# Box attention with its first norms and features in one block, and expert biases between the expert steps

## The chip, the cores and the metric

The kernel runs on one core of a Trainium2 chip. The metric is the device time of one execution in microseconds. The core has five engines that follow their own instruction streams and meet at semaphores: PE (TensorE, matmuls), DVE (VectorE), ACT (ScalarE), POOL (GpSimd) and SP (SyncE, which only issues loads here; ACT issues a few too).

## What is computed

Four layers of attention and feed-forward work are applied in turn to `x`, 32 sequences of 64 rows of 128 values. The change touches the first attention (box attention) and the feed-forward parts of the first two layers. Cut to these:

```
x = x + L0_xattn(layernorm(x), ctx, boxes)          # box attention, 16 heads of 64
x = x + L0_ffn(layernorm(x))                        # 8 experts, top 1, hidden 512
x = x + L1_xattn(...); x = x + L1_ffn(layernorm(x)) # 8 experts, top 1, hidden 128
...                                                 # two more layers

L0_xattn: g = relu(sin/cos features of box pairs @ Wg.T + bg)
          q, k, v = queries @ Wq.T + bq, ctx @ Wk.T + bk, ctx @ Wv.T + bv
          p = softmax(log(clip(g, 1e-6)) + q k.T / 8);  return (p v) @ Wo.T + bo
expert e: y = gelu(x @ w1[e] + b1[e]) @ w2[e] + b2[e];  out += weight[e] * y
```

The features of a pair of boxes are sines and cosines of 100 log of their distance and of the ratios of their sizes.

## The kernel before

The 2048 rows lie in SBUF as 16 tiles of 128 rows, in 4 groups of 4 tiles (`GRP` = 512 rows). One tile of two sequences is a unit of box attention. Each stage is an `nc.Block()`, in which every engine has its own program; the next block starts when all engines have ended the last.

**box_start (line 244)** is the first block. SP loads everything: box ends and rows, boxes, the four groups of `x`, the context, the weights. PE spreads sums of box corners over the partitions (L344, eight matmuls with 4 rows of contraction), ACT copies them to `near` (L297). DVE computes the size features (L361 to L387), the first unit's distance features (`geo.compare` L210 to L214, `geo.reduce` L229 to L235), lays the size waves (L398, L406, L409), and norms all four groups of `x`. A norm (class `Norm`) is: centre (DVE, L122 and L124), square (ACT, L131), variance (DVE, L136 and L139), root (POOL, L145), scale (DVE, L151), turn (PE, L160), keep (ACT, L167). POOL also lays `spread` (L330).

**box_attention (line 436)** opens a second block, which loops over the steps i = -1 to 16. A step of PE has, in this order: the scores of unit i (`compare`, L692), the weighted values of unit i-1 (L706), the projections of keys and queries of unit i+1 (L497), of values of unit i (L544), the output projection of unit i-1 (L552), a norm's turn, half of the box weights of unit i+1 (`relate`, L507 and L509), the turns of p of unit i (L565), the other half. DVE has: row maximum (L580), shift (L583), the biases on kT and qT (L575), then four steps on p (L599 product with g, L602 sum, L604, L606), the values' bias (L610), the output addition (L615), and the norm and geometry steps for later units. ACT has oT (L713), exp (L652), a norm's square, relu of the first half (L641), pT (L660), relu of the second half, sine (L241) and log (L219), with a table load wherever the function changes. `x + bo` is one DVE instruction over all tiles at step -1. In this loop the norms of groups 0 to 2 for the next stage are laid: centre at steps 4, 8, 12, square, variance and scale one step later, turn and keep two steps later.

**gelu_experts (line 1920)** is one block for each of the two feed-forward parts. For every group, PE runs `hidden(g, e)` and `outputs(g, e-1)` for e = 0 to 7 (L1945, L1953), ACT the gelu (L1988), DVE the weighted additions (L2018). After group 0, `routing.biases` multiplies the routing weights with the experts' biases `b2` for all four groups: turns of the weights (PE, L1887), copies (ACT, L1903), matmuls with 8 rows (PE, L1895), additions (DVE, L1911). Group 1 starts behind it.

Of the kernel before, what the change touches and what calls it, by code (L numbers as in the profile page):

```python
# [17 lines left out]
ALU = mybir.AluOpType  # L18
# [3 lines left out]
P = 128  # L22
# [29 lines left out]
    o_scaled o_turned qkv_proj bias_added bias_halved ctx_ready differed f_ready g_proj g_ready gate_ready gated gelu_ready  # L52
# [191 lines left out]
def box_start(k, t, ps, norm, geo):  # L244

    nc, sig = k.nc, k.sig
    near, sizes = geo.near_j, t["sizes"]
    with ExitStack() as ctx:
        sb = lambda n, shape: k.sb(ctx, "bf_" + n, shape)
        logs, turns, angles, waves = sb("logs", [P, S]), sb("turns", [P, 2, S]), sb("angles", [P, 2, S]), sb("waves", [P, 2, S])  # L250
        own, other = sb("own", [P, H, S]), sb("other", [P, H, S])
        flat = lambda a: a[:].rearrange("p w j -> p (w j)")
        count = [0]

        def landed(eng, *which):
            for name in which:
                eng.wait_ge(k.loaded[name].sem, k.loaded[name].count)

        with nc.Block() as block:

            @block.sync
            def _(sp):
                load, d = loader(k), k.dram
                load(sp, "ends", t["ends"][:], d["box_ends"])
                load(sp, "rows", t["rows"][:], d["box_rows"])
                for half in range(2):
                    load(sp, "boxes", t["bi"][half * S:half * S + S], d["boxes_col"])
                for half in range(2):
                    rows = slice(half * S, half * S + S)
                    load(sp, "near_weights", t["wg_near"][rows], d["L0_wg_near"][half].partition_broadcast(S))  # L270
                for g in range(NG):
                    rows = slice(g * TPG, (g + 1) * TPG)
                    load(sp, f"x{g}", k.x[:, rows, :], d["x"].rearrange("(t p) d -> p t d", p=P)[:, rows, :])
                load(sp, "size_weights", t["own_seq"][:], d["own_seq"])
                load(sp, "size_weights", t["wg_size"][:], d["L0_wg_size"])
                load(sp, "l0k", k.ctxT[:], d["ctxT"])
                for n in ("wk", "bk"):
                    load(sp, "l0k", t[n][:], d["L0_" + n])
# [49 lines left out]
            def _(pool):  # L328
# [6 lines left out]
                for n in range(NG):  # L335
                    norm.root(pool, n)
# [2106 lines left out]
```

## Time and profile before

| | |
|---|---|
| time, three runs | 2660.81 us median (2659.33 to 2668.29) |
| profiled execution | 2667.84 us, span 2666.0 us |
| PE, DVE, ACT, POOL busy in the span | 91%, 69%, 63%, 40% |
| box_start | from 0 to 40.8 us |
| box attention's loop | to 315 us |
| L0's bias stretch | 380.88 to 391.66 us |
| L1's bias stretch | 631.65 to 641.53 us |

Most of the span (from some 1000 us on) is the last feed-forward part, which the change does not touch. A timeline row has the start, the duration, the engine, the line, what is written and read, and the idle time of the engine just before it with what ended it. `PEclk` is TensorE's granted clock as a share of 2.4 GHz.

### The profile page before, as it was taken

The numbers are of one execution on the slowest core, as the hardware profiler recorded it, in microseconds if no ns is written. First come the engines' busy times: TensorE is split into PE (matmuls) and PEld (weight loads), VectorE is DVE, ScalarE is ACT, GpSimd is POOL, SyncE is SP. The second block draws the span as 40 slices with busy tenths as digits, with TensorE's granted clock in tenths as the row PEclk, the third lists the DMA queues.
The fourth block names the chain that finished last, engine by engine and source line by source line (L and its number), as shares of the span: only waits on it lengthen the run. The fifth ranks groups of instructions, "written<-read, shape, count | busy, mean of one in ns | idle before, by whom it ended". The sixth has DMA issues, their size and how long they took to land.

```text
span 2666.0 us, 60525 instructions
## 1 busy us (share of the span) xinstructions
PE 2426.3 (91%) x25552; PEld 1654.5 (62%) x25552; DVE 1834.2 (69%) x2644; ACT 1668.9 (63%) x2097; POOL 1076.6 (40%) x634
## 2 busy tenths in 40 slices
PE   5999899988778999689999999999999999999986
PEld 4999767766555556455665665665665665665653
DVE  6899512245775444678888888888888888888862
ACT  3666434333323112378888888888888888888873
POOL 1000000000000000277676667766767766767750
PEclk9999899998877999899999999999999999999998
DMA  4000110002000000000000001000100010000000
GB/s 141 2 2 2 45 29 1 1 1 74 1 1 1 1 0 1 17 2 2 2 11 26 10 2 35 10 2 2 35 10 2 2 35 10 1 2 2 2 6 12
DMA packets 36188, 36.02 MB, mean 14 GB/s; under 512 B 8500, under 2 KB 31692, under 8 KB 35020
## 3 DMA queue, kind: packets, MB, share of 16 engines
q1 hardware_dynamic: 35192, 32.04, 4.0%
q8 instruction: 204, 3.34, 0.5%
q14 instruction: 64, 0.52, 0.1%
q10 hardware_dynamic: 728, 0.11, 0.0%
HBM read 31.09 MB, written 1.05 MB: 12 GB/s over the span
## 4 chain that ended last, share of the span: by engine, by line
POOL 30%; issue 26%; PE 1%; POOLq 0%; ACT 0%; DVE 0%
POOL lt_rotated L1523 15%; POOL lt_scaled L1529 7%; POOL lt_p L1547 7%; POOL lt_xs L1539 1%; PE lt_psC L1444 1%; PE lt_psC L1452 0%; POOLq L1528 0%; PE lt_psC L1416 0%; ACT lt_gl L1598 0%; DVE lt_hT L1707 0%; POOLq L1522 0%; POOLq L1311 0%; PE lt_psD L1405 0%; PE lt_psC L1461 0%; DVE x_rows L1768 0%
## 5 line engine op out<-in xcount | busy, mean ns | idle before, releaser
L1529 POOL TENSOR_TENSOR lt_scaled<-lt_rotated,lt_norms 128x1024 f32<-128x1024 f32 x192 | 371.6, 1957 | 338.4 <-ACT lt_norms L1592 338.4
L1523 POOL TENSOR_TENSOR lt_rotated<-lt_straight,lt_crossed 128x1024 f32<-128x1024 f32 x192 | 451.3, 2372 | 25.9 <-DVE lt_crossed L1691 24.7
L145 POOL TENSOR_TENSOR ln_rstd<-ln_var,minus_half_sb 128x4 f32<-128x4 f32 x32 | 34.6, 1083 | 906.0 <-DVE ln_var L139 906.0
L1547 POOL TENSOR_TENSOR lt_p<-lt_p,lt_rsum 128x1024 f32<-128x1024 f32 x96 | 182.7, 1903 | 107.6 <-DVE lt_rsum L1748 107.6
L1697 DVE TENSOR_REDUCE lt_norm_sums<-lt_squares 128x32 f32<-128x2048 f32 x96 | 218.6, 2277 | 0.0
L2018 DVE SCALAR_TENSOR_TENSOR x_rows<-psY,route_weights,x_rows 128x128 f32<-128x128 f32 x256 | 72.1, 345 | 194.6 <-PE psY L1953 193.7
L1352 PE MATMUL lt_psA<-bank,lt_xs 128*128 128x512 f32 x384 | 194.3, 629 | 4.3 <-issue 2.2
L1988 ACT ACTIVATE hT<-psH,w_l_b 128x512 f32<-128x512 f32 x160 | 108.9, 688 | 141.2 <-PE psH L1945 138.0
L1369 PE MATMUL lt_psD<-bank,lt_xs 128*128 128x512 f32 x384 | 180.6, 593 | 2.4 <-DVE lt_p L1737 2.4
L1734 DVE TENSOR_REDUCE lt_rmax<-lt_psD 128x16 f32<-128x1024 f32 x96 | 117.6, 1225 | 93.2 <-PE lt_psD L692 93.2
L1352 PE MATMUL lt_psB<-bank,lt_xs 128*128 128x512 f32 x384 | 181.2, 594 | 0.4 <-issue 0.4
L1746 DVE TENSOR_REDUCE lt_rsum<-lt_p 128x16 f32<-128x1024 f32 x96 | 116.8, 1217 | 87.5 <-ACT lt_p L1633 87.5
L1416 PE MATMUL lt_psC<-lt_oT,bank 128*128 128x256 f32 x768 | 173.8, 379 | 0.9 <-ACT lt_gl L1598 0.9
L1444 PE MATMUL lt_psC<-lt_xn,lt_w 128*128 128x512 f32 (+1 forms) x288 | 145.2, 629 | 14.9 <-ACT lt_xn L1624 4.3
L1416 PEld LDWEIGHTS lt_psC<-lt_oT,bank 128*128 128x128 f32 x768 | 142.2, 190 | 19.0 <-issue 1.7
L1581 ACT COPY lt_oT<-lt_psC 128x1024 f32<-128x1024 f32 x96 | 96.4, 1004 | 90.1 <-PE lt_psC L706 90.1
L1574 ACT COPY lt_qT<-lt_psA 128x1024 f32<-128x1024 f32 x96 | 96.8, 1008 | 64.9 <-PE lt_psA L1398 63.8
L706 PE MATMUL lt_psC<-lt_pT,lt_v 64*64 64x64 f32 x6144 | 111.6, 220 | 23.4 <-ACT lt_rstd L1612 16.7
L1398 PEld LDWEIGHTS lt_psA<-ident_sb,lt_scaled 128*128 128x128 f32 x768 | 89.4, 141 | 69.6 <-issue 57.4
L1352 PEld LDWEIGHTS lt_psB<-bank,lt_xs 128*128 128x128 f32 x384 | 73.5, 192 | 94.0 <-issue 94.0
L1369 PEld LDWEIGHTS lt_psD<-bank,lt_xs 128*128 128x128 f32 x384 | 72.8, 190 | 93.5 <-issue 90.9
L1953 PEld LDWEIGHTS psY<-bank,hT 128*128 128x128 f32 x1024 | 121.5, 196 | 12.9 <-issue 12.9
(323 smaller groups left out, 5741.9 us busy)
## 6 DMA issues: line engine op xcount, KB each, us to landing
bank<-in_L_Wqkv SPq DMA_DIRECT2D x6, 1536.0 KB, 8.1
bank<-in_L_Wo SPq DMA_DIRECT2D x6, 512.0 KB, 9.7
bank<-in_L_ffn_w SPq DMA_DIRECT2D x1, 2048.0 KB
lt_w<-in_L_W SPq DMA_DIRECT2D x6, 341.0 KB
w_l_W<-in_L_ffn_W SPq DMA_DIRECT2D x3, 512.0 KB, 5.2
x_rows<-in_x SPq DMA_DIRECT2D x4, 256.0 KB, 4.0
ctxT_sb<-in_ctxT SPq DMA_DIRECT2D x1, 1024.0 KB, 5.8
w_l_w<-in_L_ffn_W SPq DMA_DIRECT2D x2, 512.0 KB
```

Of the source, the lines that this page charges most:

```text
L706: last = nc.tensor.matmul(ps[h2 * S:h2 * S + S, to:to + S], v[rows, at:at + S], pT[rows, of_p:of_p + S], start=True, stop=True)
L1352: last = nc.tensor.matmul(ps[:, c * GRP:(c + 1) * GRP], seen_by(n), wqkv[l % 2][:, at:at + GRP], start=True, stop=True)
L1369: last = nc.tensor.matmul(psD[:, c * GRP:(c + 1) * GRP], seen_by(n), wqkv[layer_of(n) % 2][:, at:at + GRP], start=True, stop=True)
L1416: last = nc.tensor.matmul(psC[:, GRP:GRP + 2 * P], wo[g // NG % 2][:, h, :], oT[pair % 2][:, h, :], start=(h == 0), stop=(h == HP - 1))
L1444: last = nc.tensor.matmul(psC[0:rows, which * GRP:(which + 1) * GRP], w1[l % 2][:, at:at + rows], xn[:], start=True, stop=True)
L1523: nc.gpsimd.tensor_tensor(rotated[:, which, :], straight[:, which, :], crossed[:, which, :], ALU.add).then_inc(sig("qk_rotated").sem, 1)
L1529: nc.gpsimd.tensor_tensor(v3(scaled[:, which, :], H), v3(rotated[:, which, :], H), cols(norms[:, which * H:(which + 1) * H]), ALU.mult).th ...
L1547: nc.gpsimd.tensor_tensor(v3(p[:], H), v3(p[:], H), cols(rsum[:]), ALU.mult).then_inc(sig("p_ready").sem, 1)
L1697: nc.vector.tensor_reduce(norm_sums[:, :, 0], squares[:].rearrange("p w (h e) -> p (w h) e", h=H), AX.X, ALU.add).then_inc(sig("norms_summ ...
L1734: nc.vector.tensor_reduce(rmax[:], v3(psD[:], H), AX.X, ALU.max).then_inc(sig("max_ready").sem, 1)
L1746: nc.vector.tensor_reduce(rsum[:], v3(p[:], H), AX.X, ALU.add).then_inc(sig("sum_ready").sem, 1)
L1953: last = nc.tensor.matmul(psY[:, e % 2, t * P:(t + 1) * P], hT[:, e % 2, m, t * P:(t + 1) * P], w2[:, e, m, :], start=(m == 0), stop=(m == ...
```

## The change

The block of `box_start` goes; its work becomes a class `Features`, whose parts each engine's program in box attention's block runs first. The loads are put in another order: x group 0 is third, the context is loaded in two parts, and the other groups of x stand behind the weights.

Only group 0's norm is made ahead of the loop. The norms of groups 1 to 3 join those in the loop: `norm_step` now has centres at steps 0, 1, 2, 4, 8, 12. The variance moves on DVE from behind the output addition to a place ahead of the product of p; the square stays behind exp on ACT.

PE runs two spread sums, group 0's turn, then step -1: the first projections, the other six spread sums (through psC, two buffers), and unit 0's scores. DVE lays kT and qT of unit 0 inside the features, ahead of the size waves.

The values' bias is no longer added to v. Since the rows of p sum to one, `bv @ Wo` is computed once (`fold_bias`, eight matmuls at step 0 ahead of the queries' projection, then one matmul that spreads the row) and added to `bo`. v is copied out of PSUM by ACT, behind exp, instead of added by DVE. The sum `bo` is added to x group 0 by DVE at step 2 and to groups 1 to 3 by POOL.

In both feed-forward parts the bias stretch is cut in four: in group 0, at e = 4 to 7, PE turns one group's weights behind `outputs(e-1)`, and lays the biases of the group before.

DVE's step, with the variance at its new place and the values' bias gone:

```diff
-                    if is_unit(i + 1):
-                        dve.wait_ge(*sig("k_proj").got(i + 2))
...
+                    if i >= 0 and is_unit(i + 1):
+                        add_k_bias(i + 1)
+                        add_q_bias(i + 1)
+                    if norm_step(i, 1) is not None:
+                        norm.variance(dve, norm_step(i, 1))
                     if is_unit(i):
 
                         dve.wait_ge(*sig("p_exp").got(i + 1))
...
-                        nc.vector.tensor_tensor(v[:], psB[:], bv[:], ALU.add).then_inc(sig("v_ready").sem, 1)
```

ACT's step, behind exp, and ACT's start:

```diff
                     if norm_step(i, 1) is not None:
                         norm.square(act, norm_step(i, 1))
+                    if is_unit(i):
+                        act.wait_ge(*sig("v_proj").got(i + 1))
+                        act.wait_ge(*sig("o_ready").got(i))
+                        nc.scalar.copy(v[:], psB[:]).then_inc(sig("v_ready").sem, 1)
...
+        norm.square(act, 0)
+        spread(0)
+        spread(1)
+        geo.log(act, 0)
+        norm.keep(act, 0, 0, tiles_of(psC[:, GRP:2 * GRP]))
...
+        geo.sine(act, 0)
+        spread(2)
+        spread(3)
+        geo.log(act, 1)
+        for n in range(4, 8):
+            spread(n)
```

DVE's and POOL's start:

```diff
+        norm.scale(dve, 0)
+        dve.wait_ge(*sig("near_ready").got(2))
+        geo.compare(dve, 0)
...
+        geo.reduce(dve, 0)
+        self.landed(dve, "l0k", "l0q")
+        add_k_bias(0)
+        add_q_bias(0)
...
+        nc.vector.tensor_tensor(sizes[:], own[:], other[:], ALU.add).then_inc(sig("waves_laid").sem, 1)
+        geo.compare(dve, 1)
...
+        pool.wait_ge(*sig("halves_set").got(1))
+        norm.root(pool, 0)
+        self.landed(pool, "near_weights", "eye2")
+        nc.gpsimd.tensor_tensor(t["spread"][:].rearrange("p c h i -> p (c h) i"),
```

PE's step -1 and the places of the norms:

```diff
+            starts = (None, 0, 1, 2, TPG, 2 * TPG, 3 * TPG)
+            return starts.index(i - after) if i - after in starts else None
...
+                    if i == -1:
+                        for n in range(2, 8):
+                            first.spread_sums(pe, n, psC)
```

The expert stages, PE, ACT and DVE:

```diff
+                        if g == 0 and e >= 4:
+                            routing.turn_weights(pe, e - 4)
+                        if g == 0 and e >= 5:
+                            routing.weigh_biases(pe, e - 5)
...
+                    if g == 0:
+                        routing.weigh_biases(pe, NG - 1)
...
+                        if g == 0 and e >= 4:
+                            routing.copy_weights(act, e - 4)
...
+                        if g == 0 and e >= 4:
+                            dve.wait_ge(*sig("y_added").got(e + 1))
+                            routing.add_biases(dve, e - 4)
```

## Rows read from the trace of the kernel before

**Rows 1.** The page, busy time, share of the span and instructions of each engine
```profile
PE 2426.3 (91%) x25552; PEld 1654.5 (62%) x25552; DVE 1834.2 (69%) x2644; ACT 1668.9 (63%) x2097; POOL 1076.6 (40%) x634
```

**Rows 2.** Timeline, the start: start, duration, engine, line, operation, idle time before
```profile
3.89 14.02 PE L344 MATMUL bf_ps<-bf_rows,bf_pick 4*128 4x512 f32 x16 [3.89 <-DMA bf_rows<-in_box_rows]
...
40.81 3.75 PE L497 MATMUL l_psB<-ctxT_sb,l_wk 128*128 128x128 f32 x16 [1.08 <-PEq L259]
...
47.79 1.16 PE L692 MATMUL l_psD<-l_kT,l_qT 64*64 64x64 f32 x64 [1.36 <-issue]
...
54.55 1.14 ACT L641 ACTIVATE l_g<-l_psA,l_bg 128x128 f32<-128x128 f32 x4 [1.54 <-PE l_psA L509]
```

**Rows 3.** The page, DMA issues: count, KB each, median us to landing
```profile
x_rows<-in_x SPq DMA_DIRECT2D x4, 256.0 KB, 4.0
```

**Rows 4.** Groups of instructions, 0 to 40 us: count, busy, mean ns
```profile
L124 DVE SCALAR_TENSOR_TENSOR ln_xc<-ln_sum,x_rows 128x512 f32<-128x512 f32 x4 | 2.8, 692 | 0.1
```

**Rows 5.** Timeline, POOL's spread of weights and DVE's features
```profile
6.49 3.62 POOL L330 TENSOR_TENSOR l_spread<-bf_wg_near,eye_sb 128x2048 f32<-128x2048 f32 x1 [6.05 <-DMA bf_wg_near<-in_L_wg_near]
...
8.39 2.00 DVE L210 TENSOR_TENSOR l_logs<-l_sum_i,l_near 128x256 f32<-128x256 f32 x1 [2.29 <-ACT l_near L297]
...
17.83 0.42 DVE L210 TENSOR_TENSOR l_logs<-l_sum_i,l_near 128x256 f32<-128x256 f32 x1
...
19.21 0.29 DVE L214 TENSOR_SCALAR l_logs<-l_logs 128x256 f32<-128x256 f32 x1
...
21.66 2.29 DVE L398 TENSOR_TENSOR l_waves_j<-bf_waves,bf_own_seq 128x2048 f32<-128x2048 f32 x1
```

**Rows 6.** Timeline, PE in unit 0: turns of p, then unit 1's scores
```profile
65.63 1.97 PE L565 MATMUL l_psD<-ident_sb,l_p 128*128 128x128 f32 x8 [3.11 <-DVE l_p L606]
...
70.69 1.16 PE L692 MATMUL l_psD<-l_kT,l_qT 64*64 64x64 f32 x64
```

**Rows 7.** Timeline, unit 2, a steady one
```profile
86.49 1.16 PE L692 MATMUL l_psD<-l_kT,l_qT 64*64 64x64 f32 x64
...
93.42 1.06 ACT L652 ACTIVATE l_p<-l_p 128x1024 f32<-128x1024 f32 x1
...
94.51 1.22 DVE L599 SCALAR_TENSOR_TENSOR l_p<-l_g,l_p 128x1024 f32<-128x1024 f32 x1 [0.87 <-ACT l_p L652]
...
98.59 1.09 PE L565 MATMUL l_psD<-ident_sb,l_p 128*128 128x128 f32 x8
98.59 1.14 ACT L641 ACTIVATE l_g<-l_psA,l_bg 128x128 f32<-128x128 f32 x4 [4.12 <-PE l_psA L509]
```

**Rows 8.** Timeline, unit 5, which has a norm's square and variance
```profile
140.82 1.98 PE L544 MATMUL l_psB<-l_wv,ctxT_sb 128*128 128x512 f32 x4 [1.05 <-DVE l_kT L575]
...
141.77 0.61 ACT L131 ACTIVATE ln_sq<-ln_xc 128x512 f32<-128x512 f32 x1
...
147.17 0.68 DVE L136 TENSOR_REDUCE ln_var<-ln_sq 128x4 f32<-128x512 f32 x1
...
148.13 1.05 POOL L145 TENSOR_TENSOR ln_rstd<-ln_var,minus_half_sb 128x4 f32<-128x4 f32 x1 [110.30 <-DVE ln_var L139]
```

**Rows 9.** Timeline, L0's bias stretch and group 1's start
```profile
380.88 0.60 PE L1887 MATMUL route_psT<-ident_sb,route_weights 128*8 128x128 f32 x4
...
382.68 1.15 PE L1895 MATMUL route_psB<-w_l_b,route_wT 8*128 8x128 f32 x8
...
391.66 9.36 PE L1945 MATMUL psH<-xnT,bank 128*128 128x512 f32 x16
```

**Rows 10.** Timeline, L1's bias stretch, group 1's and group 2's start
```profile
631.65 0.60 PE L1887 MATMUL route_psT<-ident_sb,route_weights 128*8 128x128 f32 x4
...
641.53 3.78 PE L1945 MATMUL psH<-xnT,w_l_w 128*128 128x512 f32 x4
...
658.86 1.88 PE L1945 MATMUL psH<-xnT,w_l_w 128*128 128x512 f32 x4
```

**Rows 11.** Busy time by stretch; after POOL's the granted clock, DMA share, GB/s
```profile
385.00:395.00 10.00, 9.13 (x32) 6.11 (x32) 2.08 (x3) 1.26 (x2) 0.00 (x0) 0.55 0.00 0
```

More of the change, by code:

```diff
@@ new lines, in spread_sums, with then @@
+    def spread_sums(self, pe, n, ps):
+        k, t, sig = self.k, self.t, self.k.sig
+        c, at = n % 2, n // 2 * GRP
+        if n > 3:
+            pe.wait_ge(*sig("near_ready").got(n - 1))
+        k.nc.tensor.matmul(ps[:, c * GRP:(c + 1) * GRP], t["pick"][:, c, :], t["rows"][:, at:at + GRP],
+                           start=True, stop=True).then_inc(sig("sums_spread").sem, 1)
+    def then(self, dve, ins):
+        ins.then_inc(self.k.sig("box_step").sem, 1)
+        self.steps += 1
+        dve.wait_ge(*self.k.sig("box_step").got(self.steps))
@@ L469, in norm_step, with norms_turned @@
         def norm_step(i, after):
-            n = (i - after - TPG) // TPG
-            return n if (i - after) % TPG == 0 and 0 <= n < NG - 1 else None
+            starts = (None, 0, 1, 2, TPG, 2 * TPG, 3 * TPG)
+            return starts.index(i - after) if i - after in starts else None
+        def norms_turned(i):
+            return 1 + sum(norm_step(j, 2) is not None for j in range(i))
         def schedule(step):
@@ L1899, in turn_weights @@
-    def turn_weights(self, act):
-        nc, sig = self.k.nc, self.k.sig
-        for g in range(NG):
-            act.wait_ge(*sig("w_turned").got(g + 1))
-            nc.scalar.copy(self.wT[:, g * GRP:(g + 1) * GRP], self.psT[:]).then_inc(sig("wT_ready").sem, 1)
-    def add_biases(self, dve):
+        pe.wait_ge(*sig("wT_ready").got(g))
+        for t in range(TPG):
+            last = nc.tensor.transpose(self.psT[:, t * P:(t + 1) * P], self.weights[:, g * TPG + t, :], self.k.ident[:])
+        last.then_inc(sig("w_turned").sem, 1)
@@ new lines, in weigh_biases, with copy_weights @@
+    def weigh_biases(self, pe, g):
+        nc, sig = self.k.nc, self.k.sig
+        pe.wait_ge(*sig("wT_ready").got(g + 1))
+        pe.wait_ge(*sig("bias_added").got(g))
+        for t in range(TPG):
+            at = g * GRP + t * P
+            last = nc.tensor.matmul(self.psB[:, t * P:(t + 1) * P], self.wT[:, at:at + P], self.b2[:], start=True, stop=True)
+        last.then_inc(sig("y_biased").sem, 1)
+    def copy_weights(self, act, g):
+        nc, sig = self.k.nc, self.k.sig
+        act.wait_ge(*sig("w_turned").got(g + 1))
+        nc.scalar.copy(self.wT[:, g * GRP:(g + 1) * GRP], self.psT[:]).then_inc(sig("wT_ready").sem, 1)
```

668 lines of the change are left out of this document (318 added, 350 removed).

## The prediction

> **What bounds the kernel now.** I read the share of each engine first: TensorE (PE) is busy for 91% of the span [rows 1], so what counts is where PE stands still or runs at half pace in the stages that the change touches. There are three such places: the first 54 us [rows 2], and the two stretches at 381 and 632 us in which the expert biases are laid [rows 9, 10]. The timeline of the start [rows 2] shows that PE has only the spread sums (16 records in 14.02 us) and four groups of transposes before the keys' projection at 40.81. Unit 0's scores start at 47.79, and ACT's second relu of that unit at 54.55; from there on the units run. In the steady loop a unit takes 15.80 us (scores at 70.69 and 86.49 [rows 6, 7]). There two chains end together: PE's own work up to the turns of p, and ACT's chain (relu, sine, log, oT, exp, which starts at 93.42 and takes 1.06) followed by DVE's four steps on p, which start at 94.51. At 98.59 PE turns p with no idle time ahead of it [rows 7]. So a microsecond less on DVE earns nothing there, and a microsecond more between exp and p is paid in full.
>
> **Start.** The second block's work no longer waits for all four norms; it waits for group 0's. I walk the new order with old durations. x0 becomes SP's third load; a load of x lands 4.0 us after its issue [rows 3], so about 5.6. Then two steps of centre at 0.69 [rows 4] (7.0), the square 0.6 and the variance with its handover 0.96 (8.6), the root 1.05 [rows 8] (9.6). Here POOL's 3.62 us spread of the weights is free to start too. In the row at 8.39 a DVE step with two SBUF operands took 2.00 us beside that POOL instruction, 0.42 when alone [rows 5]; so I add all of 3.6 to the scale (0.7) and to compare(0) (17.83 to 19.50, 1.7) [rows 5]: 15.6. Then ACT's log, taken as 0.4, and the keep, taken as 0.6 like the square of the same size [rows 8]: 16.6. From the keys' projection to the scores was 7.0 [rows 2], so qT stands at 23.5. Now DVE lays the waves, 2.29 [rows 5], and three steps of half that size (1.2 each), then compare(1), 1.7: 31.1. ACT's log 0.4 and the fifth copy 0.6 release PE's last two spread sums, which stand in its program ahead of unit 0's scores; at the slow pace of the first (two records each, 14.02 over 16 [rows 2]) they take 3.5: the scores start at 35.6 and not 47.79, 12.2 earlier. PE stood idle for some 5 us just ahead, so it restarts at half pace, as the turns at 65.63 did (1.97 against 1.09 [rows 6, 7]); I take 1.2 for that (0 to 2). **Gain 11.0**, with bounds of 8 (x0 or a POOL lock 3 us later) and 15 (sums at full pace, no lock).
>
> **Unit 0.** fold_bias adds 16 records to PE, some 1.9 us by the equal count of the keys' projection in the loop (half of 3.75, since that row ran slow [rows 2]). It is covered by the 3.11 us that PE waits for p there [rows 6]; without that cover it costs 1.9. The shorter wait leaves the clock up: from the turns at 65.63 to the scores at 70.69 it was 5.1 us, in unit 2 only 3.7 (98.59 to 102.29, 15.8 after 86.49 [rows 7]). **Gain 1.4** (0 to 1.4).
>
> **The loop.** The v eviction goes from DVE to ACT, after exp: ACT has 4.12 us idle ahead of the next relu [rows 7] and the copy takes about 1.0, so nothing (were that idle time gone, 1.0 x 16). DVE loses 16 steps and the large bo addition, some 20 us, and by the tie above earns nothing. But the variance now stands on DVE ahead of p's product, and it waits for the square, which ACT does after exp. Square 0.61 less the 0.1 that it overlaps exp, plus the variance's 0.85 to 0.96 [rows 8]: p comes 1.3 us late in units 1, 2, 3, 5, 9 and 13. **Loss 7.9** (0 if some slack were left, 9 with the handover). Before, a norm's DVE work made PE wait 1.05 for kT in units 5, 9 and 13 [rows 8]; with 1.2 us less on DVE per unit that is gone: **gain 3.2**. Three more norms are turned in the loop, two of them beneath the late p, one in the open: **loss 0.4**. Units 1 and 2 have a variance, a scale and a centre at once, and DVE reaches the next row maximum late; the nearest row is that wait of 1.05, twice; most is hidden by the late p, so I take **loss 0.7** (0 to 2.1). POOL's three bias additions (half the size of a 128x1024 step) and the roots read SBUF beside DVE's product of p; by the row at 8.39 each can hold DVE for its length of about 1.0. The first meets the centre, the others only the end of the reduction: **loss 1.3** (0 to 3).
>
> **Trainium skill.** The row shows 2.00 for a 0.42 us step beside POOL [rows 5]. The Trainium skill, page "SBUF — State Buffer", section "Who interferes with whom", says that GpSimd and VectorE share one port pair under an exclusive lock, held for a whole instruction, and that a VectorE step with two SBUF inputs is one that takes part. The trace agrees at that row; what the lock would do in full is the third rival.
>
> **The expert stages.** In L0 PE starts the bias stretch at 380.88 and group 1 at 391.66, 10.8 us; the granted clock fell meanwhile (0.55 in 385 to 395 [rows 11], mostly the lower of its two levels, 1.2 GHz), and group 1's first 16 matmuls took 9.36 [rows 9], against 16 x 0.45 = 7.2 by the 1.88 of four [rows 10]: 2.1 more. In L1 631.65 to 641.53 is 9.9, and the next four took 3.78 against 1.88: 1.9 more, of which 1.7 shows in the start of the outputs. Laid between the experts the work stays on PE: four times four transposes 0.60 and eight records 1.15 [rows 9], less the tails by which matmuls overlap, 1.6 each, 6.4 per stage (1.3 to 1.75 each). The copies and additions have a whole expert step to finish in. **Gain 6.5** in L0 (5.5 to 7.8), **4.9** in L1 (4 to 6.3), after 0.3 for the last addition, which has only a 1 us output step to hide in.
>
> **Sum.** 11.0 + 1.4 - 7.9 + 3.2 - 0.4 - 0.7 - 1.3 + 6.5 + 4.9 = 16.7. The profiled run took 2667.84 (span 2666.0 and 1.84 around it); less 16.7 it is 2651.1. That run lies 7.0 above the median 2660.81, which gives 2644.1 for the median: **2644**.
>
> **Rivals.** (1) The start hardly gains: if PE's last two sums come so late (they hang on DVE's whole feature chain and on ACT's order) that scores start at 43 or later, the gain is 3 and the time 2652. For it: the chain is serial over four engines. Against it: every step was walked with its own row. Chance 0.14. (2) The loop loses little: if the p chain had slack, or the row maxima that now come earlier pull it forward, the 7.9 fall to about 1; time 2637. Against it: exp is tied to ACT's own order, not to DVE. Chance 0.14. (3) The port lock counts in full: six roots and three additions of about 1.0 each hold DVE in the six units where p is late anyway, 9 us in place of 1.3; time 2652. For it the row at 8.39; against it, POOL comes when DVE is in one-operand reductions. Chance 0.06. (4) Slower: the 8-row bias matmuls and 8-column turns between the experts let the clock fall, as it did within the stretch before (0.55 [rows 11]), and it stays at half to the end of group 0. Three and a half expert steps of 8.6 us in L0 (7.0 and 1.6) and three of 3.4 in L1 would take twice their time, about 40 us for a saving of 17: time 2684. It decides as soon as the clock is down for more than some 17 us of these steps. Against it: before it fell only after 5 us without a full-size matmul, and now none of these pieces is longer than 1.6. Chance 0.04. That the change does nothing at the block's edge is covered by (1).
>
> **How the numbers follow.** My forecast has the rest, 0.62, with its own range of 2636 to 2653 from the bounds (not all ends at once) and from the 9 us between the runs before. The 0.3% that a measurement of this kernel can tell from no change is 8 us: faster means below 2653. Almost all of the forecast (0.59), rival (2) and somewhat over half of (1) and (3) lie there: 0.83. Same 0.13, slower 0.04. The range that leaves out 2 in 10 is 2634 to 2656.
>
> **What would show it.** Scores of unit 0 at 34 to 38 us and the second relu near 43; no 3 us wait ahead of unit 0's turns; scores 17.1 us apart after units 1, 5, 9 and 13, and PE waiting for p there, 1.3 each; 15.8 elsewhere; no wait for kT in unit 5; expert steps 1.6 longer at e = 4 to 7 of group 0 and group 1's first matmuls at full pace. It is wrong if the spread sums hold unit 0 longer, or if the norm units stay at 15.8.

## The result, and the profile after

| | time, median (runs) | ratio to the kernel before beside it, 95% interval |
|---|---|---|
| kernel before | 2661.59 us (2659.33 to 2668.29, 4) | |
| changed kernel | 2643.7 us (2641.93 to 2649.95, 4) | 0.993 [0.9917, 0.9944] |
| changed kernel, a second set | 2647.61 us (2646.89 to 2650.74, 5), before 2663.0 | 0.9946 [0.9932, 0.996] |

The change is faster, by 17.9 us in the first set and 15.4 in the second; 16.7 was forecast. That the forecast of 2644 and the first median lie 0.3 us apart is luck: the two medians of the changed kernel differ by 3.9 us. The profiled execution has a span of 2648.1 us, 17.9 less than the 2666.0 of before. Single executions of the changed kernel lie 8 us apart, with a mean granted clock of 0.966 in the faster and 0.960 to 0.963 in the slower, so no time settles a term of a microsecond. The trace does: from unit 1's scores to unit 15's it is 231.05 us in the profiled execution of the first set and 231.04 in the second. Below, "the sum of units 1 to 14" is that stretch, and a unit lasts from its scores to the next unit's; in the kernel before the sum is 225.33.

The page's first row, against [rows 1]: PE has the same share of a shorter span.

```profile
PE 2415.4 (91%) x25570; PEld 1650.3 (62%) x25570; DVE 1818.2 (69%) x2631; ACT 1682.5 (64%) x2113; POOL 1082.9 (41%) x637
```

The timeline of the start, against [rows 2, 5]:

```profile
9.34 3.62 POOL L334 TENSOR_TENSOR l_spread<-bf_wg_near,eye_sb 128x2048 f32<-128x2048 f32 x1
...
9.47 4.03 DVE L151 TENSOR_TENSOR ln_sq<-ln_xc,ln_rstd 128x512 f32<-128x512 f32 x1 [0.59 <-POOL ln_rstd L145]
...
30.13 0.42 ACT L219 ACTIVATE l_logs<-l_logs 128x256 f32<-128x256 f32 x1 [4.78 <-DVE l_logs L214]
...
30.45 1.05 ACT L308 COPY l_near<-l_psC 128x512 f32<-128x512 f32 x2
...
31.07 3.77 PE L345 MATMUL l_psC<-bf_rows,bf_pick 4*128 4x512 f32 x4 [5.84 <-ACT l_near L308]
...
34.77 1.99 PE L729 MATMUL l_psD<-l_kT,l_qT 64*64 64x64 f32 x64
...
43.91 1.14 ACT L475 ACTIVATE l_g<-l_psA,l_bg 128x128 f32<-128x128 f32 x4 [1.49 <-PE l_psA L532]
```

The walk of the prediction stands in these rows. POOL's spread (9.34) blocks DVE's scale nearly for its whole length: the scale takes 4.03 us, where 4.3 was walked (0.7 and 3.6). The last step that holds PE is the one that was named: DVE's features to ACT's log (30.13), the copies behind it (30.45), PE's last two sums (31.07, idle for 5.84), then unit 0's scores at 34.77, with 1.99 us at half pace. The second relu stands at 43.91, in [rows 2] at 54.55. From the scores to that relu it is 9.14 us, before 6.76: the granted clock is 0.50 from 31 to 40 us.

The timeline of units 0 to 5, against [rows 6 to 8]:

```profile
54.99 1.09 PE L609 MATMUL l_psD<-ident_sb,l_p 128*128 128x128 f32 x8 [1.12 <-DVE l_p L661]
...
58.69 1.16 PE L729 MATMUL l_psD<-l_kT,l_qT 64*64 64x64 f32 x64
...
82.72 1.06 ACT L486 ACTIVATE l_p<-l_p 128x1024 f32<-128x1024 f32 x1
...
82.85 1.98 PE L586 MATMUL l_psB<-l_wv,ctxT_sb 128*128 128x512 f32 x4 [1.06 <-DVE l_kT L626]
...
83.68 0.61 ACT L131 ACTIVATE ln_sq<-ln_xc 128x512 f32<-128x512 f32 x1
...
84.33 0.69 DVE L136 TENSOR_REDUCE ln_var<-ln_sq 128x4 f32<-128x512 f32 x1 [0.40 <-ACT ln_sq L131]
...
85.13 1.23 DVE L654 SCALAR_TENSOR_TENSOR l_p<-l_g,l_p 128x1024 f32<-128x1024 f32 x1
...
85.30 1.94 POOL L145 TENSOR_TENSOR ln_rstd<-ln_var,minus_half_sb 128x4 f32<-128x4 f32 x1 [11.51 <-DVE ln_var L139]
...
87.21 1.27 POOL L710 TENSOR_TENSOR x_rows<-x_rows,l_bo 128x512 f32<-128x512 f32 x1
...
87.93 1.63 DVE L661 TENSOR_TENSOR l_p<-l_p,l_rsum 128x1024 f32<-128x1024 f32 x1
...
126.92 1.16 PE L729 MATMUL l_psD<-l_kT,l_qT 64*64 64x64 f32 x64
...
140.33 1.09 PE L609 MATMUL l_psD<-ident_sb,l_p 128*128 128x128 f32 x8 [1.24 <-DVE l_p L661]
...
144.03 1.16 PE L729 MATMUL l_psD<-l_kT,l_qT 64*64 64x64 f32 x64
```

Unit 0's turns wait 1.12 and take 1.09 us, in [rows 6] 3.11 and 1.97. In unit 2 the square starts behind exp, the variance waits for it, and p starts at 85.13; PE waits 1.06 for kT. In unit 5 (126.92 to 144.03, 17.11 us) PE waits 1.24 for p. Units with a norm's turn and no variance take 16.1, and units with neither still 15.8.

The timeline of the expert stages, against [rows 9, 10]; the first two are group 0's first matmuls at e = 6 and 7, then group 1's first in L0 and in L1:

```profile
358.45 3.70 PE L1979 MATMUL psH<-xnT,bank 128*128 128x512 f32 x8
...
367.17 3.70 PE L1979 MATMUL psH<-xnT,bank 128*128 128x512 f32 x8
...
380.74 7.13 PE L1979 MATMUL psH<-xnT,bank 128*128 128x512 f32 x16
...
626.46 1.98 PE L1979 MATMUL psH<-xnT,w_l_w 128*128 128x512 f32 x4
```

These run at full pace now: 7.13 for 16 (9.36 before) and 1.98 for four (3.78).

### The profile page after: what moved, and what is told of

The parts are those of the page before. It is cut to its first block, busy times and chain, and to the rows that moved or that the text cites. A ratio compares the mean times of both kernels' runs of the same rounds, so it can differ in the third digit from the quotient of the medians.

```text
span 2648.1 us, 60621 instructions
## 1 busy us (share of the span) xinstructions
PE 2415.4 (91%) x25570; PEld 1650.3 (62%) x25570; DVE 1818.2 (69%) x2631; ACT 1682.5 (64%) x2113; POOL 1082.9 (41%) x637
## 3 DMA queue, kind: packets, MB, share of 16 engines
HBM read 30.57 MB, written 1.05 MB: 12 GB/s over the span
## 4 chain that ended last, share of the span: by engine, by line
POOL 31%; issue 26%; PE 1%; POOLq 0%; ACT 0%; DVE 0%
POOL lt_rotated L1560 16%; POOL lt_scaled L1566 7%; POOL lt_p L1584 7%; POOL lt_xs L1576 1%; PE lt_psC L1481 1%; PE lt_psC L1489 0%; POOLq L1565 0%; PE lt_psC L1453 0%; ACT lt_gl L1635 0%; DVE lt_hT L1744 0%; POOLq L1559 0%; POOLq L1348 0%; PE lt_psD L1442 0%; DVE x_rows L1805 0%; DVE lt_end L1760 0%
## 5 line engine op out<-in xcount | busy, mean ns | idle before, releaser
L743 PE MATMUL lt_psC<-lt_pT,lt_v 64*64 64x64 f32 x6144 | 112.8, 220 | 26.6 <-ACT lt_rstd L1649 16.7
L1679 ACT COPY lt_v<-lt_psD 128x1024 f32<-128x1024 f32 x96 | 97.2, 1013 | 49.8 <-PE lt_psD L1406 49.8
```

What stands on the lines that cost most here:

```text
L743: last = nc.tensor.matmul(ps[h2 * S:h2 * S + S, to:to + S], v[rows, at:at + S], pT[rows, of_p:of_p + S], start=True, stop=True)
```

## The experiments

Kernels were compared with the changed kernel by the start of unit 1's scores (58.69 and 58.90 in its two profiled executions, 70.69 before) and by the sum of units 1 to 14.

| kernel | median us | ratio [95%] | unit 1's scores | sum of units 1 to 14 |
|---|---|---|---|---|
| changed | 2643.7 and 2647.61 | 0.993 and 0.9946 | 58.69, 58.90 | 231.05, 231.04 |
| copies ahead of the log | 2643.01 | 0.9926 [0.9911, 0.9941] | 51.43 | 231.05 |
| spread behind the keys | 2641.74 | 0.9923 [0.9908, 0.9938] | 55.23 | 231.02 |
| variance behind p | 2646.44 | 0.9928 [0.9908, 0.9949] | 59.06 | 227.12 |
| square ahead of exp | 2642.38 | 0.9927 [0.9911, 0.9944] | 59.25 | 227.32 |
| norms a step later | 2638.85 | 0.9908 [0.9895, 0.9922] | 59.80 | 226.33 |
| values on DVE | 2650.27 | 0.995 [0.9935, 0.9965] | 59.47 | 234.79 |
| no row bias, one execution | 2651.3 | | 59.84 | 230.56 |
| fold of one head pair, one execution | 2646.09 | | 58.01 | 231.10 |
| fold behind the turns, one execution | 2645.11 | | 62.37 | 231.20 |
| biases in one stretch | 2655.08 | 0.997 [0.9958, 0.9982] | 58.71 | 231.00 |
| three together | 2635.3 | 0.9893 [0.9879, 0.9906] | 50.36 | 226.36 |

### The changed kernel again

No edit.

> The changed kernel itself, unaltered, on the chip and among the runs of the others, because single executions of one kernel lie up to 8 us apart with the granted clock of the later stages. The traces of the kernels with the copies ahead of the log and with the spread behind the keys stand 7.3 and 3.5 us ahead of the changed kernel's at unit 1, and still at the last stage. If such a gain stays to the end, the kernels below stand that much under this one's median. The rival: the later stages give it back (each stretch at the lower clock level comes at another place), and this median is no more than 2 us above those two.

The median is 2647.61, which is 4.6 us above the kernel with the copies moved and 5.9 above that with the spread moved; the ratios to the runs of before beside each say 5 and 6 us (0.9946 less 0.9926 and 0.9923, times 2663). By the first set's ratio (0.993) it is 1 and 2 us, and the intervals overlap, so the times don't settle whether the gains at the start stay. The traces show them still there at the attention behind L1's experts: its first matmul that writes `sh_psS` starts at 672.44 and 676.58 in those two kernels and at 679.42 in the changed one, 7.0 and 2.8 us earlier.

### Start: the copies ahead of the log

```diff
-        geo.log(act, 1)
         for n in range(4, 8):
             spread(n)
+        geo.log(act, 1)
```

> The change with ACT's last four copies of the spread sums put ahead of its log of unit 1's features. Theory (unit 0's scores stand in PE's program behind the last two spread sums, which wait for copies that wait behind that log): the sums follow one another at full pace to 26.5 us, unit 0's scores start there and not at 34.8, its box weights at 28.6 when the sizes are laid, and the second relu of unit 0 at 34.0 and not at 43.9: 9.9 us less than the changed kernel, about 2634. Rival (DVE's feature chain sets unit 0, the copies' place does not matter): the second relu stays within 2 us of 43.9 and the time within 2 us of 2643.7.

The timeline of this kernel: PE's sums, unit 0's scores, ACT's second relu.

```profile
21.25 5.91 PE L345 MATMUL l_psC<-bf_rows,bf_pick 4*128 4x512 f32 x12
...
27.08 1.99 PE L729 MATMUL l_psD<-l_kT,l_qT 64*64 64x64 f32 x64
...
36.64 1.14 ACT L475 ACTIVATE l_g<-l_psA,l_bg 128x128 f32<-128x128 f32 x4 [1.49 <-PE l_psA L532]
```

The twelve records of the sums run in one piece at full pace, the scores come 7.69 us earlier and the second relu 7.27. So the wait for the copies behind the log held the start; its price is 7.3 us, the idle 5.84 and the half pace of the last four records. 9.9 was expected, with all that follows at full pace. But PE, without idle time since 15.64, still runs the scores in 1.99 us, and the granted clock is 0.50 from 27 to 33 us: from the scores to the relu it is 9.56 us, 9.14 without the edit. So the idle time ahead of the scores is not what their half pace hangs on, as the prediction had it; what else does stays open. DVE's sizes end at 28.3 us, before the scores do, and hold nothing. The time doesn't settle the gain (0.9926 against 0.993 and 0.9946).

### Start: the spread behind the keys

```diff
         self.landed(pool, "near_weights", "eye2")
+        pool.wait_ge(*sig("k_proj").got(1))
```

> The change with POOL's spread of the weights held until the keys' projection is done. Theory (the scale of group 0's norm takes 4.03 us at 9.47 because POOL's instruction holds the SBUF port that it needs): the scale takes 0.7, the keys' projection starts at 12.7 and not at 16.06, and 0.7 of the gain is lost again when POOL then stands in the way of the size waves: unit 0's scores 2.6 us earlier, about 2641. Rival (the scale is slow for another reason, or POOL delays a later step just as much): the scores within 1 us of 34.8 and the time at 2643.7.

The timeline of this kernel: DVE's scale, POOL's spread, unit 0's scores, the second relu.

```profile
9.11 0.69 DVE L151 TENSOR_TENSOR ln_sq<-ln_xc,ln_rstd 128x512 f32<-128x512 f32 x1 [0.60 <-POOL ln_rstd L145]
...
16.31 3.62 POOL L335 TENSOR_TENSOR l_spread<-bf_wg_near,eye_sb 128x2048 f32<-128x2048 f32 x1 [7.30 <-PE l_psB L519]
...
32.30 1.99 PE L730 MATMUL l_psD<-l_kT,l_qT 64*64 64x64 f32 x64
...
40.45 1.14 ACT L476 ACTIVATE l_g<-l_psA,l_bg 128x128 f32<-128x128 f32 x4 [1.49 <-PE l_psA L533]
```

The scale takes 0.69 in place of 4.03, the scores come 2.5 us earlier (2.6 was expected), and the second relu comes at 40.45 in place of 43.91. So POOL's spread beside the scale costs the changed kernel 3.5 us at the start: 2.5 on the way to the scores, and 1.0 behind them, where PE is back at full pace sooner (8.15 us from the scores to the relu in place of 9.14).

### Loop: the variance back behind p

```diff
-                    if norm_step(i, 1) is not None:
-                        norm.variance(dve, norm_step(i, 1))
                     if is_unit(i):
...
+                    if norm_step(i, 1) is not None:
+                        norm.variance(dve, norm_step(i, 1))
                     n = norm_step(i, 0)
```

> The change with the variance back behind the output addition on DVE; all else stays. Theory (the variance, waiting for the square behind exp, delays p by 1.3 us in units 1, 2, 3, 5, 9 and 13): unit 1 falls from 17.11 to 15.8, units 5, 9 and 13 from 17.11 to 15.8, with no wait of PE for p; units 2 and 3 gain little or lose up to 0.7, since DVE then reaches their row maxima later and PE waits for kT there; in all 4 us less than the changed kernel, 2639 to 2640. Rival (the p chain has slack and the 17.11 comes from the added norms as such): the units stay at 17.1 and the time at 2643.7.

Units 5, 9 and 13 fall from 17.11 to 15.79 and unit 1 to 16.20; units 2 and 3 rise to 18.26 and 17.66, since variance and centre now stand one behind the other, ahead of the next unit's row maximum; PE waits 1.88 and 1.30 for kT there. The sum is 3.9 less. The variance's place ahead of p is a loss in units 1, 5, 9 and 13, and a gain in units 2 and 3, which follow a unit with variance, scale and centre at once. The time (2646.44, single executions from 2637.71 to 2647.5) doesn't settle the 3.9. This kernel also bears out the gain of 3.2 forecast for kT: with p on time, units 5 and 6, 9 and 10, 13 and 14 together take 3.2 us less than before (31.92, 31.92 and 31.89 against 33.04, 33.05 and 32.84).

### Loop: the square ahead of exp

```diff
+                    if norm_step(i, 1) is not None:
+                        norm.square(act, norm_step(i, 1))
                     if is_unit(i):
                         act.wait_ge(*sig("p_shifted").got(i + 1))
                         nc.scalar.activation(p[:], p[:], ACT.Exp, scale=scale).then_inc(sig("p_exp").sem, 1)
-                    if norm_step(i, 1) is not None:
-                        norm.square(act, norm_step(i, 1))
```

> ACT squares a norm's rows ahead of exp and not behind it; all else as in the changed kernel. My theory: the loss of 1.3 in a norm unit is the variance's wait for the square. Now exp comes 0.5 to 0.6 late, but the variance is done while exp runs: units 1, 5, 9 and 13 fall from 17.1 to 16.3 or 16.4, units 2 and 3, where DVE is late itself, by 0.3 at most; 3 to 4 us less than the changed kernel in the sum of the units. The rival (the length of DVE's work makes the loss): the units stay at 17.1 or grow by the 0.6 of the later exp, 17.7, 2.4 us more.

Unit 5 of this kernel, ACT's square and exp, DVE's variance and p:

```profile
131.63 0.63 ACT L131 ACTIVATE ln_sq<-ln_xc 128x512 f32<-128x512 f32 x1
...
133.29 0.68 DVE L136 TENSOR_REDUCE ln_var<-ln_sq 128x4 f32<-128x512 f32 x1
...
133.57 1.06 ACT L488 ACTIVATE l_p<-l_p 128x1024 f32<-128x1024 f32 x1
...
134.66 1.23 DVE L654 SCALAR_TENSOR_TENSOR l_p<-l_g,l_p 128x1024 f32<-128x1024 f32 x1 [0.49 <-ACT l_p L488]
```

The variance (133.29) is over before exp ends, and p waits for exp alone. Units 1, 5, 9 and 13 take 16.33, 16.32, 16.32 and 16.32: the 0.5 by which exp is later is what is left of the loss. Units 2 and 3 take 17.42 and 17.04. The sum is 3.7 less; 3 to 4 was expected. The wait for the square, not the length of DVE's work, made p late.

### Loop: norms 2 to 6 a step later

```diff
+        def late_step(i, after):
+            n = norm_step(i, after)
+            if n == 1:
+                return n
+            n = norm_step(i, after + 1)
+            return n if n is not None and n > 1 else None
...
-                    n = norm_step(i, 2)
+                    n = late_step(i, 2)
                     if n is not None:
                         norm.turn(pe, n,
...
-                    if norm_step(i, 1) is not None:
-                        norm.variance(dve, norm_step(i, 1))
+                    if late_step(i, 1) is not None:
+                        norm.variance(dve, late_step(i, 1))
```

The keep, the scale and the count of turned norms change in the same way.

> Variance, scale, turn and keep of norms 2 to 6 come one step of the loop later; norm 1 stays. My theory: what makes p late in the norm units is the square on ACT behind exp, for which the variance waits ahead of p's product. With the square done a unit earlier the variance needs no wait and stands in DVE's idle 0.8 us ahead of p: units 5, 9 and 13 fall from 17.1 to 15.8 or 15.9, unit 3 to about 16, unit 2 (centre, scale and a row addition at once) stays at 17.2, unit 1 at 17.1, each moved turn costs 0.3 elsewhere: 5 us less than the changed kernel. The rival (DVE's own length of work, not the wait, makes p late): the moved variance and the centre meet in other units, these take 16.5 to 17.1, and the total is the same within 2 us.

Unit 6 of this kernel, DVE's variance and p, with no idle time ahead of either:

```profile
150.64 0.68 DVE L136 TENSOR_REDUCE ln_var<-ln_sq 128x4 f32<-128x512 f32 x1
...
151.48 1.23 DVE L661 SCALAR_TENSOR_TENSOR l_p<-l_g,l_p 128x1024 f32<-128x1024 f32 x1
```

Units 9 and 13 fall from 17.11 to 15.79, unit 3 to 16.19; unit 5 only to 16.77, where 15.9 was expected: unit 4 now has a variance, a scale and a centre at once, and PE waits 0.42 for kT in unit 5. Unit 2 takes 17.41. The sum is 4.7 less than in the changed kernel. In unit 6 itself the variance costs nothing: 15.79. The median is 8.8 below the second set. Its trace is 3.5 ahead at the end of the units (its unit 1 began 1.1 later), 3.5 at 680 us and 8.7 at 838: what stands between the last two is a stage that no edit touches (told with the biases, below). So only some half of the 8.8 is the edit's.

### Loop: POOL's row additions out

POOL's additions to x groups 1 to 3 are replaced by a memset of a spare tile; x of these groups lacks the output and value bias.

```diff
-                        nc.gpsimd.tensor_tensor(rows, rows, bo[:].unsqueeze(1).to_broadcast([P, TPG, D]),
-                                                ALU.add).then_inc(sig("bias_added").sem, 1)
+                        nc.gpsimd.memset(spare[:, n, :], 1.0).then_inc(sig("bias_added").sem, 1)
```

> POOL's three row additions for groups 1 to 3 are replaced by a memset of a spare tile: x of these groups lacks the output and value bias, and the time is that without the additions. My theory: the additions hold DVE only at the end of p's last product (1.63 and 1.62 in units 2 and 3 against 1.22 in unit 4) and lengthen one centre (1.27 against 0.69), which is covered: with the additions gone the product takes 1.22 again and units 2 and 3 last 17.1 and not 17.5, unit 1 stays at 17.1; 0.8 us in all, too little for the time to show. The rival (the port lock in full, 1.27 each): all three units fall by 1.0 to 1.3.

Products of p in units 2 and 3, and PE's wait for kT in each:

```profile
83.42 1.98 PE L586 MATMUL l_psB<-l_wv,ctxT_sb 128*128 128x512 f32 x4 [0.49 <-DVE l_kT L626]
...
89.08 1.23 DVE L661 TENSOR_TENSOR l_p<-l_p,l_rsum 128x1024 f32<-128x1024 f32 x1
...
101.14 1.99 PE L586 MATMUL l_psB<-l_wv,ctxT_sb 128*128 128x512 f32 x4 [1.09 <-DVE l_kT L626]
...
106.20 1.22 DVE L661 TENSOR_TENSOR l_p<-l_p,l_rsum 128x1024 f32<-128x1024 f32 x1
```

Both products are back at 1.22 us (1.63 and 1.62 in the changed kernel), yet only unit 2 falls, from 17.52 to 17.12; unit 3 goes from 17.51 to 17.44, since PE waits 1.09 for kT there as before. In unit 2 the wait for kT shrinks too, from 1.06 to 0.49, and the unit falls by the 0.40 of p alone. So the lock's 0.4 counts where p is the later of the two chains, and next to nothing where kT is. The rival of the full lock falls: units 1 to 3 together take 0.5 less and not 3.

### Loop: the values' eviction on DVE

```diff
                     if is_unit(i):
-                        act.wait_ge(*sig("v_proj").got(i + 1))
-                        act.wait_ge(*sig("o_ready").got(i))
-                        nc.scalar.copy(v[:], psB[:]).then_inc(sig("v_ready").sem, 1)
...
+                        dve.wait_ge(*sig("v_proj").got(i + 1))
+                        dve.wait_ge(*sig("o_ready").got(i))
+                        nc.vector.tensor_copy(v[:], psB[:]).then_inc(sig("v_ready").sem, 1)
```

The DVE lines stand behind the last product of p, the ACT lines stood behind exp.

> The eviction of the values goes back to DVE, behind the product of p, and leaves ACT. My theory: PE and the chain relu to exp end together in a unit, so 1.2 us more on DVE behind p costs nothing in the plain units (15.80); in units 2 and 3, and 5, 9 and 13, where DVE has the most, kT comes late by up to 1.2: 2 us more than the changed kernel (0 to 5). The rival: DVE is the tie's real holder, and the moved eviction is a gain of 1.2 in each unit: 19 us more.

PE in unit 2 of this kernel:

```profile
84.77 3.01 PE L582 MATMUL l_psB<-l_wv,ctxT_sb 128*128 128x512 f32 x4 [1.95 <-DVE l_kT L622]
```

Plain units stay at 15.80: the move to ACT earned nothing there, as forecast. The sum grows by 3.7 us, not 19. 2.5 of it is unit 2, 20.00 in place of 17.52: PE waits 1.95 for kT, and its next matmuls take 3.01 in place of 1.98 at a granted clock of 0.70 (84 to 88 us). The rest is 0.2 in unit 1 and 0.4 each in units 4, 6 and 10; units 5, 9 and 13, where a late kT was expected, stay at 17.11. So the eviction's move is worth 3.7 us in the changed kernel, most of it in unit 2, since the change brings more norm work into units 1 and 2.

### Unit 0: a fold of one head pair

`fold_bias` multiplies one head pair in place of eight (2 records in place of 16); the rest of the value bias's fold is left out of the result.

```diff
-                    for h in range(HP):
-                        last = nc.tensor.matmul(psC[0:1, 0:D], bv[:, h:h + 1], wo[:, h, :], start=(h == 0),
-                                                stop=(h == HP - 1))
-                    last.then_inc(sig("bias_folded").sem, 1)
+                    nc.tensor.matmul(psC[0:1, 0:D], bv[:, 0:1], wo[:, 0, :], start=True,
+                                     stop=True).then_inc(sig("bias_folded").sem, 1)
```

> fold_bias multiplies one of its head pairs only (2 records in place of 16); the rest of the value bias's fold is left out of the result, and the time is that without it. My theory: the fold lies in the wait for unit 0's p and keeps PE's clock up there. Without it the turns of unit 0 stand where they stood (within 0.3 us), the wait ahead of them grows from 1.1 to about 2.7, and the clock falls in it, as in the kernel before: the turns take about 2.0 in place of 1.09 and from the second relu to unit 1's scores it is 16.1 in place of 14.8. Rival A: the fold is on PE's path, the turns come up to 1.7 earlier. Rival B: the clock holds through a wait of 2.7 us, and nothing changes: the 1.4 had another cause.

PE in unit 0:

```profile
54.31 1.09 PE L607 MATMUL l_psD<-ident_sb,l_p 128*128 128x128 f32 x8 [2.65 <-DVE l_p L659]
...
58.01 1.16 PE L727 MATMUL l_psD<-l_kT,l_qT 64*64 64x64 f32 x64
```

The turns stand 11.08 us behind the second relu (43.23), as in the changed kernel: the fold's length is covered. But the wait of 2.65 left the clock up, the turns took 1.09, and relu to scores is 14.78, also as before the edit. By this kernel alone the fold was not what kept the clock: its rival B held.

### Unit 0: the fold behind the turns

```diff
-                        if i == 0:
-                            fold_bias()
                         norm.kept(pe, (i + 1) // TPG + 1)
...
                         last.then_inc(sig("p_turned").sem, 1)
+                        if i == 0:
+                            fold_bias()
```

> The whole fold moves on PE from ahead of unit 1's queries to behind unit 0's turns of p; the computation is the same. It settles what the kernel with a fold of 2 records left open: there the wait ahead of the turns was 2.65 us, short of the 3.11 of the kernel before. Now it is about 3.0. Theory A (the fold in the wait keeps the clock up, as predicted): the granted clock falls in the wait or just behind it, the turns take about 2.0, the fold behind them 2 to 3.8, and from the second relu to unit 1's scores it is 18 us or more. Theory B (the clock would have held without it, and the fall in the kernel before hangs on something earlier): turns 1.09, fold 1.9 in the open, 16.6 from the relu to the scores, 1.85 more than in the changed kernel: the price of the fold without its cover.

PE in unit 0, turns and fold:

```profile
54.98 1.09 PE L607 MATMUL l_psD<-ident_sb,l_p 128*128 128x128 f32 x8 [3.15 <-DVE l_p L661]
...
56.00 3.57 PE L541 MATMUL l_psC<-l_wo,l_bv 128*1 128x128 f32 x16
```

With nothing of the fold in it the wait is 3.15 us. The turns still run at full pace, and right behind them the clock is at its lower level (0.50 in 57 to 58 us): the fold takes 3.57 us in place of 1.91, and from the second relu (43.90) to unit 1's scores (62.37) it is 18.47, 3.69 more than with the fold in the wait. So with the whole fold or two records of it in the wait the clock stayed up, and with none it fell; whether it is the work in the wait or the shorter wait (1.12, 2.65 and 3.15 us) that decides, these executions, one of each edited kernel, don't separate. The price of the fold without that cover is 3.7 us, twice the 1.9 named in the prediction.

### Experts: the biases in one stretch

The expert stages as in the kernel before, the box attention as changed.

```diff
-                        if g == 0 and e >= 4:
-                            routing.turn_weights(pe, e - 4)
-                        if g == 0 and e >= 5:
-                            routing.weigh_biases(pe, e - 5)
...
-                for g in range(NG):
+                group(0)
+                routing.biases(pe)
+                for g in range(1, NG):
                     group(g)
```

> The change with the expert stages as they were before, all four bias groups behind group 0. Theory (PE's idle time and the clock that falls in that stretch cost 6.5 us in L0 and 4.9 in L1): 11.4 us more than the changed kernel, 2655, with the clock near 0.5 again behind the stretch and group 1's first matmuls at half pace. Rival (the gain of the change comes from box attention alone): within 3 us of 2643.7.

Group 1's first matmuls in L0 of this kernel, in part at half pace again:

```profile
385.67 10.09 PE L1982 MATMUL psH<-xnT,bank 128*128 128x512 f32 x16
```

The median is 2655.08, 7.5 above the second set of the changed kernel and 11.4 above the first. The trace shows 7.89 us lost at L0's stretch and 14.25 by the start of the attention stage behind L1's, where 11.4 was expected: in L0 the clock falls some 4 us into the stretch (0.50 in 378 to 380 us), in the kernel before some 5 us into it. The attention stage that follows gives half of the loss back. Busy times of that stage, first in the changed kernel, then in this one (the third number from the end is PE's granted clock):

```profile
679.00:843.00 164.00, 123.65 (x1231) 92.99 (x1231) 108.99 (x194) 49.46 (x68) 10.83 (x20) 0.76 0.00 1
```

```profile
694.00:850.00 156.00, 119.18 (x1231) 90.28 (x1230) 108.86 (x193) 49.65 (x68) 10.88 (x20) 0.80 0.00 1
```

The same 1231 PE records are busy for 4.5 us less at a clock of 0.80 than at 0.76. Between the same two matmuls of this stage it is 164.6 us in the kernel before, 163.1 and 163.2 in the two profiled executions of the changed kernel, 155.7 here, 157.9 with the spread behind the keys, 158.0 with the norms a step later, 163.2 with three edits together. The change touches nothing there; where its half-pace stretches fall differs from kernel to kernel. Part of what an edit saves upstream is lost or doubled there.

### Three edits together

The copies ahead of the log, the spread behind the keys, and norms 2 to 6 a step later, with the diffs above.

> The copies ahead of the log, the spread behind the keys, and norms 2 to 6 a step later, all in one kernel. At the start: keys' projection at 12.4 as with the spread late, the twelve sums in one run from 19, scores of unit 0 at about 25, the second relu at 34.3 and not 43.9: 9.6 us, a microsecond less than the two gains of 7.3 and 3.5 added, since both end at DVE's sizes. In the loop 5 us as above. Sum: 14.5 us below the changed kernel. The rival: the start's gains overlap wholly (7.3 in all) and the loop gives nothing: 7 us below it.

The start of this kernel, PE's sums, unit 0's scores and the second relu:

```profile
18.53 8.51 PE L346 MATMUL l_psC<-bf_rows,bf_pick 4*128 4x512 f32 x12
...
26.97 1.99 PE L737 MATMUL l_psD<-l_kT,l_qT 64*64 64x64 f32 x64
...
35.58 1.14 ACT L483 ACTIVATE l_g<-l_psA,l_bg 128x128 f32<-128x128 f32 x4 [1.49 <-PE l_psA L540]
```

The median is 2635.3, 12.3 below the second set of the changed kernel, with intervals that don't meet: the lowest median here (14.5 below was expected). The second relu stands at 35.58 where 34.3 was expected: the clock falls earlier (0.66 in 18 to 27 us), the twelve sums take 8.51 in place of the 5.91 with the copies alone, and of the spread's 3.5 us only 1.06 adds to what the copies gain. The loop's part is 4.7, as alone.

## Why the prediction came out as it did

The terms, as predicted and as the profiled execution has them:

| term | predicted | measured | by |
|---|---|---|---|
| start, to the second relu | +11.0 | +10.6 | 54.55 to 43.91 |
| unit 0, relu to unit 1's scores | +1.4 | +1.36 | 16.14 to 14.78 |
| loop, sum of units 1 to 14 | -7.1 | -5.7 | 225.33 to 231.05 |
| L0 biases | +6.5 | +6.2 | group 1's outputs 13.14 earlier, group 0's step e = 2 6.90 |
| L1 biases | +4.9 | +5.0 | group 1's outputs 16.68 earlier, group 0's step e = 3 11.64 |
| sum of the terms | 16.7 | 17.6 | |
| between the terms | none | -0.9 | above all the first steps of group 0 in both parts |
| lead behind L1's biases | 16.7 | 16.7 | group 1's outputs 16.68 earlier |

The marks of the bias terms are the first hidden steps of group 0 that run at full pace in both executions. In L0, before and after:

```profile
335.27 3.60 PE L1945 MATMUL psH<-xnT,bank 128*128 128x512 f32 x8
...
400.85 3.73 PE L1953 MATMUL psY<-bank,hT 128*128 128x128 f32 x32
```

```profile
328.37 3.60 PE L1979 MATMUL psH<-xnT,bank 128*128 128x512 f32 x8
...
387.71 3.73 PE L1987 MATMUL psY<-bank,hT 128*128 128x128 f32 x32
```

Counted from group 0's first matmul the two terms would be 6.6 and 3.8, from its first outputs 7.4 and 4.9, as the stretches at the lower clock lie elsewhere there (L0's first matmuls run at 0.50 in 309 to 313 us, at 1.00 in 316 to 320 before). So these two terms are known to about a microsecond, and that the lead of 16.7 meets the forecast is in part luck: the loop came out 1.4 better, the start 0.4, L0's biases 0.3 and the stretches between 0.9 worse. Of the 17.9 in the span, 1.5 came only in the untouched stage named above (163.1 us in place of 164.6).

**Start.** The path was right: two experiments take out the two holders that the walk named, and the start moves by 7.3 and 3.5 us. The scores were 0.8 us earlier than walked. The term for the restart was too small: half pace behind the scores cost 2.4 us (9.14 less 6.76), where 1.2 was taken with bounds of 0 to 2. Its reason, the idle time just ahead, is not borne out, as the scores ran at half pace without it too. The two errors cancel in part.

**Unit 0.** Right in size, and the clock falls when the fold is elsewhere; but two records of it did as well as sixteen. The price without the cover was set too low, 1.9 where 3.7 was measured, since the fold then runs at half pace itself.

**Loop.** The step that missed is the pair of terms "Loss 0.7" for the late DVE in units 1 and 2 and "Loss 1.3" for POOL's additions: 2.0 in all, added to the late p and to the turns. They overlap. For units 1 to 4 the prediction has 3.9 for p, 0.4 for turns and these 2.0, 6.3 in all; measured are 1.31, 1.72, 1.71 and 0.29, which is 5.0. A unit pays for the later of kT and p and not for both: without POOL's additions unit 3 stays within 0.1 of what it was while PE waits for kT. The term for POOL measured 0.5. The rest held: p late by 1.3, seen in units 1, 5, 9 and 13, the kT wait of [rows 8] gone from unit 5 (3.2 us, by the kernel with the variance behind p), and the eviction of v worth nothing in plain units. That the wait for the square is the cause is shown by the square ahead of exp (16.32 in place of 17.11) and by the norms a step later.

**Experts.** Right within the microsecond named: each piece adds its length to its expert step (8.72 us from 358.45 to 367.17, where 7.0 and 1.6 were added up), and the granted clock is 1.00 in every stretch from 349 to 395 us, where it was 0.55 in 385 to 395 before [rows 11]. The fourth rival, a fall of the clock in group 0, has nothing in the trace for it; the first and the third neither. The second, a loop that loses little, has 1.4 us of the 7 that it needed.

## What to carry to other kernels

Where two engines' chains end together in a unit, price an added delay on each chain and take the larger of the two, not their sum. Before moving a reduction ahead of the critical step, look at what it waits for on the other engine: moved work is cheap, a wait in front of the tied step costs its full length in every unit, and starting the reduction a unit later took it away in units 9 and 13. Small filler work on PE in a long wait can be worth more than its own length, through the clock of what follows (3.7 us for a fold of 1.9 here). Where the clock changes within a stretch, choose the marks of a term where both kernels run at the same pace.

## What the runs showed of the hardware

**Who waits in a port conflict.** POOL's root beside DVE's product of p took 1.94 us (85.30), 1.05 in [rows 8], while DVE's step lasted its usual 1.23: DVE had begun 0.17 us earlier. With the variance behind p it is the other way round; rows of POOL and of DVE in unit 1 of that kernel:

```profile
73.42 1.33 POOL L710 TENSOR_TENSOR x_rows<-x_rows,l_bo 128x512 f32<-128x512 f32 x1
...
73.53 1.37 DVE L229 TENSOR_SCALAR l_turns<-l_logs,phase_sb 128x256 f32<-128x256 f32 x1
```

POOL's addition began 0.11 us earlier, and a DVE step with one tensor operand took 1.37 in place of 0.35. The Trainium skill, page "SBUF — State Buffer", section "Who interferes with whom", says that whoever issues first gets the shared pair for its whole instruction and the other is blocked, and that steps of this kind can take part too; these rows agree. The prediction's lock term had DVE wait each time; for the six roots it was POOL, off the path.

**The clock in stages that aren't dense.** One untouched stage of 1231 PE records took from 155.7 us to 164.7 (without the row bias), with mean granted clocks from 0.80 down to 0.74. That is as much as most edits here are worth, so a term was read from the trace of its own stage. One and the same program varies too: from 838 us on the two profiled executions of the changed kernel need 1809.6 and 1806.1 us.

**The clock without idle time.** With the copies ahead of the log PE has no idle time from 15.64 us on, and the granted clock, 0.95 on average in 20 to 27 us, is 0.50 from 27 to 33. What ran just before were the twelve records of the sums, with 4 rows of contraction; that these are the cause is not shown.
